# Score estimate contracted over 128 rows instead of 64

**Trace summary.** How to read it: one execution, slowest core, us unless ns; L and a number is a source line. 1 busy time by engine, 2 the same in 40 slices (tenths; PEclk the granted TensorE clock), 3 DMA queues, 4 the chain that set the end, 5 groups by cost and what they waited for, 6 DMA issues and landing times. The chain is left out here.

```text
span 674.2 us, 17635 instructions; the slowest of 8 cores (669.8 to 674.2 us)
## 1 busy us (share of the span) xinstructions
PE 576.3 (85%) x6906; PEld 454.3 (67%) x6906; DVE 488.2 (72%) x746; ACT 471.5 (70%) x1003; POOL 468.6 (70%) x488
## 2 busy tenths in 40 slices
PE   0045999999999999999999999999999997695887
PEld 0034678777967886797789679877967885463454
DVE  3699885697589659767965995697589652665985
ACT  3475786697679668866976886787679673364773
POOL 6627569777967886696779678767967881341695
PEclk9996899999999999999999999999999997655899
DMA  7941910011001001100100020011001000970000
GB/s 195 324 73 54 255 43 2 6 40 26 3 20 34 17 3 35 33 2 19 36 18 2 20 49 2 6 32 34 2 21 33 18 2 1 278 237 1 0 1 8
DMA packets 25874, 33.54 MB, mean 50 GB/s; under 512 B 3904, under 2 KB 20672, under 8 KB 25024
## 3 DMA queue, kind: packets, MB, share of 16 engines
q1 hardware_dynamic: 25792, 32.41, 18.0%
HBM read 23.36 MB, written 0.13 MB: 35 GB/s over the span
## 5 line engine op out<-in xcount | busy, mean ns | idle before, releaser
L316 POOL TENSOR_TENSOR PL<-PR 128x384 f16<-128x384 f32 x136 | 196.5, 1451 | 12.5 <-ACT PR L419 2.0
L551 DVE TENSOR_TENSOR PL<-PR 128x640 f16<-128x640 f32 x136 | 120.9, 893 | 101.3 <-ACT PR L419 101.3
L419 ACT ACTIVATE PR<-psS 128x1024 f32<-128x1024 f32 x136 | 139.6, 1026 | 64.4 <-PE psS L696 55.9
L543 DVE TENSOR_REDUCE maxes<-psS 128x4 f32<-128x1024 f32 x136 | 165.8, 1224 | 4.0
L292 POOL TENSOR_TENSOR KS<-Kf,KS 64x256 f16<-64x256 f32 x136 | 91.5, 673 | 62.2 <-ACT Kf L390 62.1
L307 POOL TENSOR_TENSOR VP<-Vf,VP 128x256 f16<-128x256 f32 x136 | 89.0, 654 | 37.9 <-ACT VP L410 24.0
L389 ACT ACTIVATE KS<-psK 64x256 f16<-64x256 f32 x224 | 84.8, 379 | 10.7 <-PE psK L609 9.4
L707 PE MATMUL psK<-VP,PR 128*128 128x129 f16 x1088 | 84.6, 220 | 1.7 <-ACT PR L419 1.7
L696 PE MATMUL psS<-QA,KS 128*128 128x256 f16 x544 | 81.9, 273 | 2.2 <-DVE KS L525 2.2
L696 PE MATMUL psS<-QB,KU 65*128 65x256 f16 x544 | 80.6, 272 | 0.0
L707 PEld LDWEIGHTS psK<-VP,PR 128*128 128x128 bf16 x1088 | 71.2, 98 | 7.9 <-POOL VP L307 2.9
(11 more groups left out here) (258 smaller groups left out, 1055.4 us busy)
## 6 DMA issues: line engine op xcount, KB each, us to landing
W_late<-in_experts SPq DMA_DIRECT2D x11, 768.0 KB, 12.2
KU<-KS SPq DMA_DIRECT2D x64, 128.0 KB, 2.3
W_early<-in_experts SPq DMA_DIRECT2D x6, 768.0 KB, 13.4
W_early<-in_ctx SPq DMA_DIRECT2D x4, 1024.0 KB, 20.5
KS<-in_L_xattn_Wkv SPq DMA_DIRECT2D x1, 2048.0 KB, 14.6
OT<-in_L_xattn_Wq SPq DMA_DIRECT2D x1, 1024.0 KB, 8.0
Wout<-in_L_xattn_Wout SPq DMA_DIRECT2D x1, 1024.0 KB, 27.1
KU<-KS SPq DMA_DIRECT2D x16, 32.0 KB, 1.9
```

The lines of the kernel that those rows point to most:

```text
L316: nc.gpsimd.tensor_tensor(PL[:, buf, CUT:], PR[:, buf, CUT:], hi, ALU.subtract).then_inc(rest_pool, 1)
L419: nc.scalar.activation(PR[:, buf, :], psS[:, buf, :], ACT.Exp, scale=S_SCALE).then_inc(probs, 1)
L543: nc.vector.tensor_reduce(maxes[:, ds(s, 1), :], psS[:, buf, :].rearrange("p (u n) -> p u n", u=4), AX.X, ALU.max).then_inc(guess_read, 1)
L551: nc.vector.tensor_tensor(PL[:, buf, 0:CUT], PR[:, buf, 0:CUT], hi, ALU.subtract).then_inc(rest_dve, 1)
```

**Timings so far.**

| what | before |
|---|---|
| median of 3 runs | 675.56 us (674.74 to 676.07) |
| the profiled execution's span, slowest core (7) | 674.2 us |
| granted TensorE clock, the two dies | 0.943, 0.944 |
| busy PE / DVE / ACT / POOL | 576.3 / 488.2 / 471.5 / 468.6 us |
| projection of one pair, 254.00 to 282.20 us: busy PE / DVE / ACT / POOL, clock | 26.46 / 27.09 / 24.03 / 19.19 us, 1.00 |
| maximum of one guess, VectorE, x136 | 165.8 us, 1224 ns each |
| k low of head 0, VectorE | 420 ns each |
| starts of successive maxima at 258.77 and 260.48 us | 1.71 us apart |
| idle of PE before the guess, ended by the maximum | 9.4 us |

**Reference program.**

```python
x = layer_norm(x, ln_m_g, ln_m_b)
lat = layer_norm(latents, ln_l_g, ln_l_b)
q = lat @ Wq
kv = jnp.concatenate([x, lat], axis=1) @ Wkv
k, v = jnp.split(kv, 2, axis=-1)            # 16 heads of 64, 4352 keys
dots = jnp.einsum('bhid,bhjd->bhij', q, k) * scale
attn = jax.nn.softmax(dots, axis=-1)
out = jnp.einsum('bhij,bhjd->bhid', attn, v) @ Wout
```

**Modification.** The guess's matmuls take all 128 rows of `QA` and `KS` (q high times k high plus q high times k low), where they took the 64 rows of k high. Their number, columns and outputs are the same. In front of each guess stand waits for k low of head 0 and of head 1 of that same step, where the wait for k high stood.

```diff
-                        pe.wait_ge(k_hi, at + s + 1)
-                        if s == 1:
-
-                            pe.wait_ge(k_lo, at + 1)
-
+                        pe.wait_ge(k_lo, at + s + 1)
+                        pe.wait_ge(k_lo2, at + s + 1 + AHEAD)
                         for i in range(IH):
                             for h in range(2):
                                 u = h * IH + i
-                                rows = slice(64 * h, 64 * h + 64)
-                                last = nc.tensor.matmul(psS[:, buf, u * SLOT:(u + 1) * SLOT], QA[rows, h, i * P:(i + 1) * P],
-                                                        KS[rows, h, ds(s * SLOT, SLOT)], start=True, stop=True)
+                                last = nc.tensor.matmul(psS[:, buf, u * SLOT:(u + 1) * SLOT], QA[:, h, i * P:(i + 1) * P],
+                                                        KS[:, h, ds(s * SLOT, SLOT)], start=True, stop=True)
                         last.then_inc(guess, 1)
```

**Outcome.** New time over old: 1.0466, so slower.

The changed kernel takes 706.55 us (median of 4 runs, 706.11 to 706.87), the kernel before 675.15 us (median of 4, 674.54 to 676.07). The ratio is 1.0466 (95% interval 1.0452 to 1.048): 31.4 us slower. Two of eleven further runs of the kernel before, and one of the four runs of the last experiment, had a lower granted clock on the cores of one die; every time and ratio here leaves them out.

The account below looks back on a forecast made before the run. The prediction took a two-step loop closed by the new waits as the bound, 1.94 us a step instead of 1.73. With 2.5, 0.6 and 0.5 us, a pair loses 3.5, eight 28: 703 us, 8 times in 10 between 690 and 711.

Parts of the forecast that it names:

- The matmuls cost little: Key projection steps on TensorE: four matmuls busy 0.60 us against 0.40, gaps of about 0.1 us each side; step near 1.75 us.
- The predicted ring: Loop over two key projection steps through ScalarE, GpSimd and TensorE: 1.85 + 0.07 + 1.1 + 0.86 = 3.88 us, 1.94 a step.
- About 12 steps lose 2.5 us: Middle of a pair's key projection: some 12 steps take 1.94 us instead of 1.73, losing 2.5 us.
- The first guesses of a pair come 0.6 us later: Start of each pair: the first guesses come about 0.6 us later.
- The last maximum is put off by 0.5 us: End of each pair: the last guess waits for VectorE's k low behind two maxima, delaying the maximum about 0.5 us.
- A pair loses 3.5 us, eight 28 us: Whole kernel: each of eight pairs loses 3.5 us, 28 us in all.
- the prediction's three terms: Losses within one pair: 2.5 us over some 12 steps, about 0.6 at the first guesses, about 0.5 at the last maximum.
- The exponential steps stay as they are: Exponential steps of each pair: no change in time.
- The way to no loss: Key projection: ScalarE and low parts run ahead, waits over when TensorE arrives; about 675 us; chance of within 0.2% 0.04.

Follow-up runs that it names:

- the last experiment: The changed kernel (128 rows, both waits) with TensorE doing a step's values ahead of the guess: 685.91 us, ratio 1.0164 to the kernel before.

**Why the prediction was right.**

The main cause: the guess (the four matmuls that estimate a step's scores) now waits for k low of its own step, the float16 low part of the keys, which GpSimd ends last, and TensorE's fixed order puts that guess ahead of the next key projection, from which, by way of ScalarE, GpSimd's low part for the guess two steps on is made. This closes a ring over two steps, 3.95 us in the changed kernel's timeline, where two steps had taken 3.51 us. With the new waits alone, the guess still over 64 rows, the kernel took 702.2 us; with the 128 rows alone, over the keys of the step before, whose low parts were already there, 676.2 us. The kernel before took 674.6 us beside both.

Point by point, for the predicted 703 us (690 to 711) against 706.55 us:

- *The matmuls cost little, as gaps around the 64-row guess pay for them.* Right. The matmuls' busy time rose from 54.0 to 82.1 us, but with the 128 rows alone the kernel lost 1.6 us. With the waits in place the rows cost more, since the guess is then a link of the ring: 31.4 us for the whole change against 27.6 us for the waits alone. The predicted ring allowed for that, with 1.1 us from the guess to the next key projection. From the key projection to the guess TensorE takes 0.65 us instead of 0.75, from the guess to the next key projection 1.11 instead of 1.00. The Trainium skill, "TensorEngine Tiling (Array Packing)", section "Key Properties", says that changing the tiling mode drains TensorE; the lost 0.1 us ahead of and behind the 64-row guess, between products of 128 rows, agree with that, and both are gone when all have 128 rows.
- *The waits close a ring of 3.88 us.* Right in its links, 0.07 us short: 1.85 us from ScalarE's start to GpSimd's end, 1.11 to the key projection and 0.85 on to ScalarE were within 0.01 us of the terms; the mis-sized term was the way from GpSimd's end to the guess, put at 0.07 and measured at 0.14 us. A step took 2.00 us, not 1.94. That GpSimd's part is the binding one in the middle of a pair was shown by leaving its wait out: with 64 rows and the wait for VectorE's k low only, the step stayed at 1.76 us and the kernel took 689.74 us. That the ring runs through TensorE's order was shown by doing the values ahead of the guess in the changed kernel: the step went back to 1.76 us, the kernel to 685.91 us.
- *About 12 steps lose 2.5 us, from 1.73 to 1.94 us a step.* Measured 2.63 us over eleven, from 1.76 to 2.00. Part of the closeness is luck: the step of before was put 0.03 us too low and the one after 0.06 too low, and one step too many was counted; twelve steps from the measured 1.76 to the predicted 1.94 would have given 2.2 us.
- *The first guesses of a pair come 0.6 us later.* Measured 0.50 us, up to the pair's fifth guess.
- *The last maximum is put off by 0.5 us.* Short: to the end of `tops`, VectorE's small instruction that makes the row for the exponent from the maximum, it was 0.71 us. The last guess's wait for k low behind two maxima brought 0.36 us; the other 0.35 us, 2.8 us over eight pairs, weren't foreseen: `tops` took 0.52 us instead of 0.17, and now lies beside a GpSimd instruction, with which it ends. The prediction had no term for it; its range of 690 to 711 us had room.
- *A pair loses 3.5 us, eight 28 us.* Measured 3.81 and 30.5 us; the prediction's three terms, 2.5 + 0.6 + 0.5, make 3.6 us and were rounded down. Of the 3.5 us between 703 and 706.55, 2.5 lie in the pairs, mostly in their ends (0.2 us more than the term said, 1.7 over eight pairs); about 0.9 us (31.4 - 30.5) are left over when one pair is taken eight times, and the rest is the rounding of the time before to 675 us.
- *The exponential steps stay as they are.* Right: from the end of `tops` to the next pair they take 29.8 us in both.
- *The way to no loss, that the low parts are ready when TensorE arrives*, did not come about: in the changed kernel GpSimd's low part ended at 275.72 us and TensorE had by then been waiting for it. Already in the trace of before it ended 0.20 us after the guess had started (277.92 and 277.72).

**What to carry to other kernels.**

A new wait is priced along the ring that it closes, not by how late its signal is in the old trace: here the signal came 0.20 us after the guess's old start, and each step of the whole stretch lost 0.24 us, since a late guess makes the low part two steps on late as well. Walk from the new wait through the waiting engine's own order to whatever feeds the signal, add up the links from rows, and divide by the number of steps the ring spans; what does not feed the signal can be put ahead of the waiting instruction: here the values, which gave back about 20 of the 31.4 us. And a matmul's busy time was no price where 64-row and 128-row products alternate (29 us more of it cost 1.6 us): read the starts of the neighbours.

**What the runs showed of the hardware that was not expected.**

- Two 64-row products side by side next to 128-row products gave no time back: four 64-row matmuls with their neighbours' gaps took the same place on TensorE (1.75 us a step) as four 128-row matmuls (1.76 us), at a granted clock of 1.00 (2.4 GHz) in this stretch of the kernel before. The 1.76 us are those of the kernel with the 128 rows alone, where nothing waits in the middle of a pair.
- VectorE's `tops` (the row for the exponent, 128x4, float32 to float16, 0.17 us alone) took 0.52 to 0.53 us in all eight pairs of the changed kernel and, in the pair shown, ended 0.02 us after the GpSimd instruction that had begun 0.16 us ahead of it. With 64 rows and the wait for VectorE's k low only, it took 0.62 to 0.64 us in six pairs, and ended 0.03 us after GpSimd's, which there had begun 0.05 us ahead; in the other two pairs of the same run, where no GpSimd instruction ran beside it (in one the next began at 411.67 us, after `tops` at 411.31), it took 0.17 us. With the 128 rows alone, where GpSimd had ended 0.32 us earlier (282.72 against 283.04), it took 0.17 us too. The Trainium skill, "SBUF — State Buffer", section "SBUF: two separate sides", says that VectorE in a two-port mode and GpSimd hold a shared pair of ports in turn, each for a whole instruction. These ends agree; that `tops` runs in such a mode, no run here shows by itself.
- In the kernel with 64 rows and the wait for VectorE's k low only, TensorE stood still for 1.65 us before the last guess of every pair. On the slowest core the granted clock then fell to about half (0.51, 1.2 GHz) for some 3.4 us in one pair, and fell in the last pair too, and the first of these pairs took 1.6 us longer than its neighbours (64.02 against 62.43 us). In the other six pairs the same wait was followed by no fall, and two cores had none at all, so the wait alone doesn't decide it; no run here shows what does.
